# Sorted mixture of experts: tiles scatter their results to token order, the combination reads them back with plain loads in halves, and the gate logits are computed wide

### Which function is being tuned?

```python
def _L0_ffn_ref(x, gate_w, gate_bias, w1, w2, w3, sw1, sw2, sw3):
    # DIM = 256, INTER = 512, E = 8, TOPK = 2
    xt = x.reshape(-1, DIM)
    logits = xt @ gate_w.T
    scores = jax.nn.softmax(logits.astype(jnp.float32), axis=-1)
    biased = scores + gate_bias
    _, indices = jax.lax.top_k(biased, TOPK)
    weights = jnp.take_along_axis(scores, indices, axis=1)
    combine = (jax.nn.one_hot(indices, E) * weights[..., None]).sum(axis=1)
    y = jnp.zeros_like(xt)
    for e in range(E):
        y = y + _mlp(xt, w1[e], w2[e], w3[e]) * combine[:, e:e + 1]
    return (y + _mlp(xt, sw1, sw2, sw3)).reshape(shape)
# _mlp(x, w1, w2, w3) = (silu(x @ w1.T) * (x @ w3.T)) @ w2.T
# out = _layernorm(x + ffn(x))
```

### What was edited?

- The token matrix, its sorted copy in DRAM and the zero fill get one more column (rows of 257 floats), which holds where the result of this row has to go: token number for the first choice, 4096 + token number for the second, and a row of waste for padding. VectorE writes the column, once for each choice, so all first choices are scattered before the second.
- In the sorted tiles VectorE copies the column to an index (`place_of`), and GpSimd scatters the tile's result straight to token order.
- The combination fetches by plain loads of 2 x 256 rows for each half group, in three pairs of buffers of 256 rows (GB is still 3), from the sync queue.
- Combination (`finish`) works by half groups, one a step from FIRST_FIN on; the root (`norm`) and scaling (`scale`) come two steps later, with two sets of the small tiles.
- The gate logits are computed with the gate as the stationary operand, 512 tokens wide, copied out by VectorE, and turned by 32 small matmuls against the identity (`by_token`), ahead of all turns of the tokens; the ranks follow the first up step (RANKS_AT).

```diff
--- before.py
+++ after.py
-FIRST_FIN = 3
+FIRST_FIN = 2
+RANKS_AT = 0
+RENUMBER_AT = 2, 2
...
-                sp.wait_ge(zeros_set, 1)
-                sp.dma_start(xd.rearrange("(n p) d -> p n d", p=P), zeros[:, :].unsqueeze(1).to_broadcast([P, NX, D])
+                sp.wait_ge(zeros_set, 2)
+                sp.dma_start(xd.rearrange("(n p) d -> p n d", p=P), zeros[:, :].unsqueeze(1).to_broadcast([P, NX, D + 1])
...
             def store(b):
...
             def first():
...
-                dve.memset(zeros[:, :], 0.0).then_inc(zeros_set, 1)
+                dve.memset(zeros[:, 0:D], 0.0).then_inc(zeros_set, 1)
                 for n in range(8):
...
-        xtok = sb("xtok", [P, NS, D])
+        xtok = sb("xtok", [P, NS, D + 1])
+        token = sb("token", [P, NS])
+        place_of = sb("place_of", [P, NX], U32)
...
-        xgt = [xtok[:, XB + i, :].rearrange("p (k t) -> p k t", k=KT) for i in range(2)]
-        yx = [xtok[:, XB + 2 + i, :] for i in range(YB)]
-        got = [[xtok[:, XB + 2 + YB + 2 * i + n, :] for n in range(2)] for i in range(GB)]
+        xgt = [xtok[:, XB + i, 0:D].rearrange("p (k t) -> p k t", k=KT) for i in range(2)]
+        yx = [xtok[:, XB + 2 + i, 0:D] for i in range(YB)]
+        got = [[xtok[:, XB + 4 * i + 2 * n:XB + 4 * i + 2 * n + 2, 0:D] for n in range(2)] for i in range(GB)]
...
-        yo = xtok[:, 0:SUB, :]
...
+        yo = xtok[:, 0:SUB, 0:D]
...
+        lg = [hid[g // IT][0:E, g % IT, :] for g in range(NG)]
...
+                wait(sp, "placed", i - XB + 1)
...
-            for i in range(NX):
-                if i + XB < NX:
-                    load(i + XB)
-                wait(sp, "y_copied", i + 1)
-                sp.dma_start(yd[i * P:(i + 1) * P, :], yx[i % YB]).then_inc(yx_stored[i % YB], 16)
+            for i in range(XB, NX):
+                load(i)
...
+            def fetch(u):
...
+                wait(sp, "added", 4 * (u - GB + 1))
+                for n in range(2):
+                    first = n * B * T + u * 2 * P
+                    sp.dma_start(got[u % GB][n], yd[first:first + 2 * P, :].rearrange("(s p) d -> p s d", p=P)
+                                 ).then_inc(gathered[u % GB], 16)
...
+            for i in range(YB):
+                sp.wait_ge(yx_stored[i], 16 * len(range(i, NX, YB)))
+            for g in range(GB):
+                fetch(g)
             for g in range(NG):
+                for u in range(2 * g + GB, min(2 * g + GB + 2, 2 * NG)):
+                    fetch(u)
...
             def score(g):
...
-                for s in range(SUB):
-                    for kt in range(KT):
-                        mm = pe.matmul(ps_g[:, 0, :, g * SUB + s], xt[:, g, kt, s * P:(s + 1) * P], gate[:, kt, :],
-                                       start=kt == 0, stop=kt == KT - 1)
-                if g == NG - 1:
-                    mm.then_inc(S["g_full"], 1)
+                wait(pe, "l_copied", g - 3)
+                for kt in range(KT):
+                    mm = pe.matmul((ps_a + ps_b)[g % 4][0:E, :], gate[:, kt, :], xt[:, g, kt, :], start=kt == 0,
+                                   stop=kt == KT - 1)
+                mm.then_inc(S["l_full"], 1)
...
+            def by_token():
...
+                for g in range(NG):
+                    wait(pe, "l_copied", g + 1)
+                    for s in range(SUB):
+                        mm = pe.matmul(ps_g[:, 0, :, g * SUB + s], lg[g][:, s * P:(s + 1) * P], ident[0:E, 0:E],
+                                       start=True, stop=True)
+                mm.then_inc(S["g_full"], 1)
             def turn(g, half):
...
+            by_token()
+            for g in range(NG):
                 for half in range(2):
...
-            shared(range(N_EARLY), lambda k, it: ranks() if (k, it) == (0, 2) else None)
+            shared(range(N_EARLY), lambda k, it: ranks() if (k, it) == (0, RANKS_AT) else None)
...
             def norm(g):
-                act.preload_act_table_set("natural_log_exp_and_others")
+                if g < NG - 1:
+                    act.preload_act_table_set("natural_log_exp_and_others")
...
-                act.activation(rs[:, :], mv[:, :, 1], ACT.Ln, bias=eps_t[:, 0:1]).then_inc(S["rs_ln"], 1)
+                r = rs[g % 2]
+                act.activation(r[:, :], mv[g % 2][:, :, 1], ACT.Ln, bias=eps_t[:, 0:1]).then_inc(S["rs_ln"], 1)
...
-                act.activation(rs[:, :], rs[:, :], ACT.Exp, scale=-0.5).then_inc(S["rs_ready"], 1)
-                act.preload_act_table_set("silu_and_others")
+                act.activation(r[:, :], r[:, :], ACT.Exp, scale=-0.5).then_inc(S["rs_ready"], 1)
+                if g < NG - 2:
+                    act.preload_act_table_set("silu_and_others")
             def scale(g):
...
                 for s in range(SUB):
-                    act.activation(yo[:, s, :], acc[g][:, s, :], ACT.Identity, scale=rs[:, s:s + 1],
-                                   bias=shift[:, s:s + 1]).then_inc(S["y_ready"], 1)
+                    act.activation(yo[:, s, :], acc[g][:, s, :], ACT.Identity, scale=rs[g % 2][:, s:s + 1],
+                                   bias=shift[g % 2][:, s:s + 1]).then_inc(S["y_ready"], 1)
...
-                act.activation(xtok[:, 2 * n:2 * n + 2, :], (ps_t, ps_o[1])[n % 2][:, :, :], ACT.Copy
+                act.activation(xtok[:, 2 * n:2 * n + 2, 0:D], (ps_t, ps_o[1])[n % 2][:, :, :], ACT.Copy
...
-            wait(act, "g_sub", 1)
-            act.activation(g_e[:, :, :], g_e[:, :, :], ACT.Exp).then_inc(S["g_exp"], 1)
+                if n == 1:
+                    wait(act, "g_sub", 1)
+                    act.activation(g_e[:, :, :], g_e[:, :, :], ACT.Exp).then_inc(S["g_exp"], 1)
...
-                if n >= FIRST_FIN:
-                    g, late = divmod(n - FIRST_FIN, 2)
+                if n >= FIRST_FIN + 2:
+                    g, late = divmod(n - FIRST_FIN - 2, 2)
                     if late:
...
+            norm(NG - 2)
...
-                    dve.tensor_tensor(acc[k][:, s, :], xtok[:, k * SUB + s, :], ps_o[half][:, s % 2, :],
+                    dve.tensor_tensor(acc[k][:, s, :], xtok[:, k * SUB + s, 0:D], ps_o[half][:, s % 2, :],
...
-            def finish(g):
...
-                wait(dve, "o_added", SUB * (g + 1))
-                for s in range(SUB):
+            def finish(g, half):
...
+                wait(dve, "o_added", SUB * g + 2 * half + 2)
+                for s in (2 * half, 2 * half + 1):
...
-                    dve.wait_ge(gathered[j % GB], 32 * (j // GB + 1))
+                    dve.wait_ge(gathered[j // 2 % GB], 32 * (j // 2 // GB + 1))
                     for n in range(2):
                         if n:
...
-                        dve.scalar_tensor_tensor(acc[g][:, s, :], got[j % GB][n], wts[n][:, j:j + 1], acc[g][:, s, :],
-                                                 ALU.mult, ALU.add).then_inc(S["added"], 1)
-                for s in range(SUB):
+                        dve.scalar_tensor_tensor(acc[g][:, s, :], got[j // 2 % GB][n][:, s % 2, :], wts[n][:, j:j + 1],
+                                                 acc[g][:, s, :], ALU.mult, ALU.add).then_inc(S["added"], 1)
+                for s in (2 * half, 2 * half + 1):
...
-                wait(dve, "y_ready", SUB * g)
-                for s in range(SUB):
-                    wait(dve, "stats", g * SUB + s + 1)
-                    dve.bn_aggr(mv[:, s, :], stats[:, s, :]).then_inc(S["aggr"], 1)
+                if half:
+                    wait(dve, "y_ready", SUB * (g - 1))
+                    for s in range(SUB):
+                        wait(dve, "stats", g * SUB + s + 1)
+                        dve.bn_aggr(mv[g % 2][:, s, :], stats[:, s, :]).then_inc(S["aggr"], 1)
             def shifts(g):
...
-                dve.scalar_tensor_tensor(shift[:, :], mv[:, :, 0], -1.0, rs[:, :], ALU.mult, ALU.mult
-                                         ).then_inc(S["shifted"], 1)
+                dve.scalar_tensor_tensor(shift[g % 2][:, :], mv[g % 2][:, :, 0], -1.0, rs[g % 2][:, :], ALU.mult,
+                                         ALU.mult).then_inc(S["shifted"], 1)
...
+            dve.tensor_copy(xtok[:, :, D], token[:, :]).then_inc(S["numbered"], 1)
...
+            for g in range(NG):
+                wait(dve, "l_full", g + 1)
+                dve.tensor_copy(lg[g], (ps_a + ps_b)[g % 4][0:E, :]).then_inc(S["l_copied"], 1)
...
                 for it in range(IT):
+                    if (k, it) == RENUMBER_AT:
+                        wait(dve, "scattered", 16 * NS)
+                        dve.tensor_scalar(xtok[:, :, D], token[:, :], float(B * T), None, ALU.add
+                                          ).then_inc(S["numbered"], 1)
                     if k < N_EARLY:
...
-                        if (k, it) == (0, 2):
+                        if (k, it) == (0, RANKS_AT):
...
+                dve.tensor_copy(place_of[:, i:i + 1], xg[i % XB][:, D:D + 1]).then_inc(S["placed"], 1)
             def x_hidden(i):
...
```

(65 more changed lines are left out.)

### Where does the old version spend its time?

The page is one execution under the profiler, slowest core; times in us unless marked ns, Lnnn a source line. Parts: engine busy times, 40 slices in busy tenths (PEclk is TensorE's granted clock), DMA queues, the critical chain, the costliest instruction groups (busy, mean ns, idle before and its releaser), DMA issues. The chain is left out here.

```text
span 4386.0 us, 121395 instructions
## 1 busy us (share of the span) xinstructions
PE 3881.3 (88%) x50142; PEld 2998.7 (68%) x50142; DVE 2634.3 (60%) x6119; ACT 1800.3 (41%) x4131; POOL 416.7 (9%) x793
## 2 busy tenths in 40 slices
PE   5898898898898898898898885999999998899996
PEld 4777777777777777787777775666666666466653
DVE  4777777777777777777777773444545552322224
ACT  3444444444444444444444431455555553122214
POOL 0010010010010010010010010000000000500004
PEclk8999999999999999999999997999999997999998
DMA  1000000000000000000000001200000003211113
GB/s 66 5 10 2 9 10 2 9 10 2 9 10 2 9 10 2 9 10 2 9 10 2 7 7 61 90 20 17 19 12 19 19 19 158 98 40 45 46 47 103
DMA packets 71468, 113.93 MB, mean 26 GB/s; under 512 B 7552, under 2 KB 59392, under 8 KB 68992
## 3 DMA queue, kind: packets, MB, share of 16 engines
q1 hardware_dynamic: 64896, 90.39, 6.0%
q0 software_dynamic: 6144, 16.79, 1.2%
HBM read 67.57 MB, written 39.58 MB: 24 GB/s over the span
## 5 line engine op out<-in xcount | busy, mean ns | idle before, releaser
L1175 POOL COPY XB<-gram 32x128 f32<-32x128 f32 (+1 forms) x640 | 287.9, 450 | 2326.1 <-DVE gram L954 2093.1
L1454 ACT ACTIVATE x_sc<-x_sc,x_mx 128x256 f32<-128x256 f32 x512 | 253.7, 497 | 277.5 <-DVE x_mx L1522 277.5
L989 DVE TENSOR_TENSOR XB<-XB,tmp 128x31 f32<-128x31 f32 (+15 forms) x992 | 340.4, 343 | 34.1
L986 DVE TENSOR_TENSOR tmp<-NB,XB 128x31 f32<-128x31 f32 (+15 forms) x992 | 338.9, 342 | 29.7
L1522 DVE CUSTOM_DVE_ANT_0 x_sc<-x_ps_s,x_am 128x256 f32<-128x256 f32 x512 | 186.4, 421 | 266.4 <-PE x_ps_s L1367 266.4
L427 PE MATMUL ps_out<-gram,w_sb 64*64 64x64 f32 x2048 | 254.4, 224 | 0.0
L426 PE MATMUL ps_out<-gram,u_sb 64*64 64x64 f32 x2048 | 254.3, 225 | 0.0
L424 PE MATMUL ps_out<-big,st 64*64 64x64 f32 x1536 | 232.3, 248 | 16.7 <-issue 16.1
L319 PE MATMUL pj<-big,kc 64*64 64x192 f32 x2048 | 211.5, 333 | 25.4 <-ACT sp L665 9.4
L425 PE MATMUL ps_out<-big,st 64*64 64x64 f32 x1536 | 221.2, 226 | 0.0
L2070 DVE COPY f_xtok<-f_ps_o 128x256 f32<-128x256 f32 x71 | 30.1, 425 | 313.4 <-PE f_ps_o L1822 313.4
(11 more groups left out here) (256 smaller groups left out, 9582.1 us busy)
## 6 DMA issues: line engine op xcount, KB each, us to landing
xd_scratch<-x_zeros SPq DMA_DIRECT2D x1, 9088.0 KB, 38.8
f_xtok<-xd_scratch SPq DMA_DIRECT2D x71, 128.0 KB, 2.2
yd_scratch<-f_xtok SPq DMA_DIRECT2D x71, 128.0 KB, 1.7
xin<-in_xT SPq DMA_DIRECT2D x16, 256.0 KB, 3.2
y<-in_xT SPq DMA_DIRECT2D x16, 256.0 KB, 3.0
x_scratch<-x SPq DMA_DIRECT2D x16, 256.0 KB, 2.9
x_x<-x_scratch SPq DMA_DIRECT2D x16, 256.0 KB, 3.1
x_cx<-in_ctxT SPq DMA_DIRECT2D x16, 256.0 KB, 3.1
```

The costliest lines, as they stand in the source:

```text
L986: dve.tensor_tensor(t, NB[:, s + 1:HALF, s:s + 1].to_broadcast([P, n, m]), XB[:, s:s + 1, 0:m].to_broadcast([P, n, m]), ALU.mult).then_inc ...
L989: dve.tensor_tensor(XB[:, s + 1:HALF, 0:m], XB[:, s + 1:HALF, 0:m], t, ALU.subtract).then_inc(inv, 1)
L1175: pool.tensor_copy(dv[rows, s, cs, :, :], G[h][rows, s, cs, :, half * HALF:half * HALF + HALF]).then_inc(S["diag"], 1)
L1454: act.activation(sc[:, h % SB, qt, :], sc[:, h % SB, qt, :], ACT.Exp, scale=-1.0, bias=mx[:, h % SB, qt:qt + 1], accum_out=sums[:, h % SB, ...
```

### How fast was the old version?

| | before |
|---|---|
| median of 3 runs | 4384.28 us (4383.26 to 4384.35) |
| the profiled execution's own time | 4387.77 us |
| its span in the trace | 4386.0 us |
| TensorE (PE) busy, whole span | 3881.3 us, 88% |
| VectorE (DVE) busy | 2634.3 us, 60% |
| ScalarE (ACT) busy | 1800.3 us, 41% |
| GpSimd (POOL) busy | 416.7 us, 9% |
| mean granted TensorE clock | 0.952 |

### What did the forecast say?

The prediction took gathers every 15.2 us to pace the old 132 us tail, and TensorE the new one. Tail saving 33 us and routing 1 us: 4384.3 - 33 - 1 = about 4350 us, range 4337 to 4366.

### What happened to the run time?

The edit saved 1.0% of the run time.

The changed kernel takes 4338.48 us (median of five runs, 4337.42 to 4350.73), against 4384.28 us before: a ratio of 0.9896, 95% interval [0.9885, 0.9907], faster by about 46 us. Its profiled execution took 4350.73 us with a span of 4348.8 us; it is the slowest of the five.

The account below looks back on a forecast made before the run.

Parts of the forecast that it names:

- TensorE would set the tail's pace: Tail, shared expert beside the combination: after the change TensorE sets the pace, 4 x (8 x 1.72 + 2 x 3.62) = 84 us.
- about 5 us of stalls: Tail after the change: some 5 us of stalls on top of TensorE's 84 us, within a forecast tail of 99 us.
- The end behind the last matmul: End of the tail: some 10 us from TensorE's last matmul through add, statistics, scaling and store.
- the saving: Tail, first matmul to the span's end: 99 us instead of 132 us, 33 less.
- Why the old tail was slow: Old tail: gathers every 15.2 us set the pace, eight single issues a group, each after an addition freed one of three buffers.
- Routing: Routing stretch, gate logits to last scatter: slots 4 us earlier, 3 us lost between scatter halves, net 1 us gained.
- The two scatter rounds: Routing stretch: the second half of the scatters must wait for the first half to land, about 3 us lost.
- the scatter of each sorted tile and its small copy: Sorted loop: one scatter a tile and one small copy stay under the tile's TensorE work, adding no time.
- The danger named: Routing scatters: 1,028-byte rows make each of 64 take 2 us, TensorE stands 45 us longer, about 4396 us; slower 0.05.

### Why the time fell by 46 us and the prediction came near it

The main cause: in the kernel before, the tail (the last 132.0 us, in which TensorE runs the shared expert on the last four groups beside the combination of all eight) was paced by a closed ring between VectorE and ScalarE inside each group: additions, statistics, root, table load, silu, product, scaling, silu, product, and the next group's additions. It took 15.2 to 15.3 us a group, of which 2.6 to 2.7 us were a wait for a gather, while TensorE needs 10.3 us for the half group of shared expert beside it. One turn in the timeline of the kernel before, from additions to additions (in brackets the idle time before and what ended it):

```profile
4344.86 2.83 DVE L2018 SCALAR_TENSOR_TENSOR f_xt<-f_xtok,f_wts,f_xt 128x256 f32<-128x256 f32 x6
...
4346.13 0.95 POOL L2126 DMA_INDIRECT f_xtok<-yd_scratch,f_slot  x1 [5.37 <-DVE f_xt L2018]
...
4350.31 1.00 DVE L2018 SCALAR_TENSOR_TENSOR f_xt<-f_xtok,f_wts,f_xt 128x256 f32<-128x256 f32 x2 [2.62 <-DMA f_xtok<-yd_scratch,f_slot]
...
4353.49 1.28 ACT L1873 ACT_TABLE_LOAD   x1
...
4354.79 0.60 ACT L1864 ACTIVATE f_sil<-f_ps_a 128x512 f32<-128x512 f32 x1
...
4360.18 2.84 DVE L2018 SCALAR_TENSOR_TENSOR f_xt<-f_xtok,f_wts,f_xt 128x256 f32<-128x256 f32 x6
```

GpSimd stood for 5.37 us before it could refill the buffer that the first additions freed, and VectorE then waited 2.62 us for the gather into it. The new order of the combination (halves, and root and scaling later) opens the ring, and TensorE then runs through the tail without a wait: 132.0 us became 93.4 us. With that order alone, the gathers and their buffers as before, the tail took 95.7 us, so the order brings 36.3 of the 38.6 us. In that order halves alone (93.5 us) and the later root alone (95.1 us) each open the ring; both were tried with the plain loads. With the plain loads alone and the order as before it took 112.5 us: they take the wait for the gather out of the ring (15.2 to 12.5 us a group) but leave it closed. The gains overlap and don't add up; once the order is new, the loads bring 2.3 us, all of it behind TensorE's last matmul.

The prediction said 4350 us, and 4338.48 was measured, close to the lower end of its range. Step by step:

- That TensorE would set the tail's pace after the change, at 84 us: right, it measured 82.7 us (eight half groups of 10.32 us and a little). The forecast counted 3.62 us, the length of a down step's row, where the next step starts after 3.45 us.
- That about 5 us of stalls would come on top: wrong, there were none. The end behind the last matmul was put at 10 us and took 10.7. So the tail was 93.4 us where 99 was forecast, and the saving 38.6 where 33 was.
- Why the old tail was slow: this step failed. The forecast came out near all the same, because it rested on TensorE's pace after the change and the change held both the loads and the new order; that part was luck. The prediction took the 15.2 us between gathers for the pace of eight single issues into three buffers. But eight issues take 10.0 us (one each 1.25 us), which just fits under TensorE's 10.3; the remaining 5 us were GpSimd waiting for VectorE's additions, which waited in the ring. With the same gathers and buffers under the new order that wait fell from 38.6 to 4.5 us. The chain of waits ran through a DMA because the gather was the last thing to arrive in each turn of the ring. Who took the gathers for the cause might have kept the plain loads and dropped the reordering, and lost 19 of the 38.6 us.
- Routing, put at 1 us net (slots 4 us earlier, 3 us lost between the two scatter rounds): the term was too small, it measured 5.6 us. The slots came 6.6 us earlier, and by the traces that comes from moving the turns of the tokens, not from the wide logits. Before, seven groups' turns stood between the narrow logits (8 columns out) and took 12.6 us there; now they all come behind. The logits themselves got no cheaper: eight narrow ones took 26.5 us, the wide ones 17.0 us and their own turn 11.1 us, and 2.0 us more were a wait for tokens. That makes the logits ready 8.8 us earlier, of which 2.2 us were lost because the turns and an up step now stand ahead of the ranks. So narrow logits with the turns behind them would have done about as well; this is an estimate from the two traces, and no run made that change alone (the run with the old routing put back the turns too). The two scatter rounds cost 2.1 us, where 3 were forecast: 3.2 us lie between the starts of the two scatters at the border, instead of 1.27. Another 1.1 us lie between the last landing and the tail, no more than this stretch varies between kernels with the same code there (420.1 to 421.5 us). With the whole routing put back the first part of the stage grew by 6.9 us.
- That the scatter of each sorted tile and its small copy would stay hidden: right. From the first sorted tile's up product to the tail it took 416.4 us after and 417.5 us before.
- The danger named, that rows of 1,028 bytes would slow the 64 scatters to 2 us each: it didn't come. They follow each other every 1.27 us, as they did with 1,024 bytes.

The terms that were off, 5.6 us in the tail and 4.6 us in routing, make 10 of the 11.5 us between forecast and result. The turns between two narrow logits, in the timeline of the kernel before:

```profile
3718.84 1.09 PE L1724 MATMUL f_ps_t<-f_ident,f_xt 128*128 128x128 f32 x4
...
3719.72 1.06 PE L1724 MATMUL f_ps_o<-f_ident,f_xt 128*128 128x128 f32 x4
...
3720.58 3.42 PE L1712 MATMUL f_ps_g<-f_gate,f_xt 128*128 128x8 f32 x16
```

The table load in the ring took 1.28 us; with plain loads and the old order it began 0.02 us after the root, and the silu began 0.02 us after it. The Trainium skill ("ScalarE: Activation LUTs", section "What ACT_TABLE_LOAD costs") gives 1283 ns for the load and 1380 ns more for a drain. The trace agrees with the load, and the drain does not show: there is no room for it between root, load and silu.

### What carries over to other kernels?

When a chain repeats once per group, write down all that lies between two of its turns, on every engine, before naming the link that ends last as the cause: here the last link was a gather, worth 2.7 of 15.2 us, and the rest was two engines passing one group back and forth in program order. Such a ring opens as soon as it is shorter than the bottleneck's own step, by splitting the work or by moving one link a step later; here either alone was enough (tails of 93.5 and 95.1 us, 93.4 with both). Gains that act on the same ring don't add: 19.5 us from the loads alone and 36.3 us from the order alone, 38.6 together. And where one edit changes the form of some work and its place, count both: the wide logits were made together with a move of 12.6 us of turns, and by the traces the move accounts for the gain.

### What did the hardware show that was not expected?

An indirect scatter of 128 rows followed the one before every 1.27 us, with rows of 1,024 as of 1,028 bytes; the gathers came every 1.25 us. Both kinds have GpSimd busy for 0.95 to 0.96 us, and then 0.30 us pass in which it waited for nothing that the profile shows.

TensorE's granted clock in routing changed with what it ran, while it was busy without a break in all these windows. Windows of the trace before (stretch, its length, busy time and instructions of each engine, granted clock, DMA share, GB/s), while it ran narrow logits and turns:

```profile
3710.00:3720.00 10.00, 10.00 (x50) 10.00 (x49) 0.00 (x0) 2.36 (x5) 0.00 (x0) 0.50 1.01 429
```

and after, in the last wide logits and then in the narrow matmuls that turn them:

```profile
3712.00:3716.00 4.00, 4.00 (x11) 0.77 (x9) 1.36 (x2) 0.00 (x0) 0.00 (x0) 1.00 0.99 422
3716.00:3720.00 4.00, 4.00 (x33) 4.00 (x32) 0.68 (x1) 0.00 (x0) 0.00 (x0) 0.86 1.01 430
3720.00:3724.00 4.00, 4.00 (x21) 4.00 (x20) 0.00 (x0) 0.00 (x0) 0.00 (x0) 0.50 1.00 426
```

At 1.00 (2.4 GHz) the wide logits take 1.72 us a group (the first two, at 0.50 and 0.56, took 3.6 and 3.1 us); at 0.50 (1.2 GHz) 21 narrow matmuls passed in 4 us, and 33 in the 4 us before, whose mean clock was 0.86. The wide logits won 9.5 us over the narrow ones, 17.0 against 26.5 us, and the turn of the logits, which ran mostly at the lower clock, took 11.1 us: more than the win.
